# A two-layer cross-attention kernel: the layer-0 product with the weights in float32 instead of three split passes, fewer operations per tile on VectorE and GpSimd, and a new order on every engine

## The diff under test

- `weigh0` is one float32 matmul of the loaded context tile and the normalised weights, instead of three fp32r matmuls.
- `norm0` writes the normalised weights over the exponentials; `p0_high`, `p0_low` and their buffers are gone. The ring of layer-0 weights has 6 places and one for the last tile, where it had 4 and one.
- `sum_weights` makes one addition per tile instead of two.
- The context tiles have two buffers, by the parity of the batch; `x` is loaded from the queue of SyncE.
- `rowmax1` reduces two PSUM banks in one instruction (2 x 402 scores). The last chunk of keys is moved back so that it has 402 keys too. The bias is made by `tensor_scalar`.
- The hardware loop over the pairs is written out, and all four order tables are new. In them the layer-1 projection of a batch comes at the end of a body and no longer at the start of the next.

```diff
 TENSOR_ORDER = (
-    ("project_q1", "b", 0), ("weigh0", "a", 2), ("scores1", "b", 0), ("scores1", "b", 1), ("scores1", "b", 2),
-    ("scores1", "b", 3), ("turn_x", "c", 0), ("weigh0", "a", 3), ("scores0", "a", 7), ("scores0", "a", 8),
...
+    ("scores1", "b", 2), ("scores1", "b", 3), ("turn_x", "c", 0), ("weigh0", "a", 1), ("weigh0", "a", 2),
+    ("scores0", "a", 7), ("turn_x", "c", 1), ("scores1", "b", 4), ("scores1", "b", 5), ("scores1", "b", 6),
+    ("scores1", "b", 7), ("weigh0", "a", 3), ("scores0", "a", 8), ("project_q0", "c", 0), ("weigh0", "a", 4),
+    ("scores1", "b", 8), ("scores1", "b", 9), ("scores1", "b", 10), ("scores1", "b", 11), ("scores0", "a", 9),
...
+    ("exp0", "a", 4), ("exp0", "a", 5), ("norm0", "a", 3), ("x_turned", "c", 0), ("ctx_split", "a", 2),
+    ("exp1", "b", 0), ("exp1", "b", 1), ("x_turned", "c", 1), ("norm0", "a", 4), ("exp0", "a", 6), ("exp0", "a", 7),
+    ("norm0", "a", 5), ("exp1", "b", 2), ("q0_high", "c", 0), ("exp1", "b", 3), ("exp0", "a", 8), ("norm0", "a", 6),
...
+    ("bias_row1", "b", 0), ("q1_low", "b", 0), ("max0", "a", 5), ("ctxT_low", "a", 2), ("rowmax1", "b", 0),
+    ("rowmax1", "b", 1), ("recip0", "a", 4), ("bias1_of", "b", 0), ("recip0", "a", 5), ("xT_low", "c", 0),
+    ("max0", "a", 6), ("max0", "a", 7), ("xT_low", "c", 1), ("rowmax1", "b", 2), ("rowmax1", "b", 3),
...
+    ("sum_weights", "a", 3), ("ctx_low", "a", 2), ("sum_weights", "a", 4), ("sum_weights", "a", 5), ("ctx_low", "a", 3),
+    ("sum_weights", "a", 6), ("sum_weights", "a", 7), ("sum_weights", "a", 8), ("sum_weights", "a", 9),
+    ("sum_weights", "a", 10), ("sum_weights", "a", 11), ("sum_weights", "a", 12), ("rsqrt_var", "a", 0),
+    ("rsqrt_var", "a", 1), ("sum_weights", "c", 1), ("ctx_low", "c", 0), ("sum_weights", "c", 2), ("ctx_low", "c", 1),
+    ("residual1", "a", 0),
...
+    R0 = 6
     def ring0(i):
-        return 4 if i == MT - 1 else i % 4
+        return R0 if i == MT - 1 else i % R0
     def before0(a, i):
-        last = i - 4 if 4 <= i < MT - 1 else (i + 8 - MT if i < 4 else -1)
-        if last < 0 and isinstance(a.n, int) and a.n == 0:
-            return None
-        return MT * a.n + last + 1
+        back, last = (1, i) if i == MT - 1 else ((0, i - R0) if i >= R0 else (1, i + MT - 1 - R0))
+        return None if back and first(a) else (back, last)
+    def summed(n, i):
+        return (MT - 1) * n + max(i, 1)
...
-    chunks = [(c, min(MPAD, c + CHUNK)) for c in range(0, MPAD, CHUNK)]
-    last_lo = chunks[-1][0]
-    assert CHUNK <= BANK and len(chunks) == 4
+    KC = 4
+    last_lo = (KC - 1) * CHUNK
+    chunks = [(c, c + CHUNK) for c in range(0, last_lo, CHUNK)] + [(M - CHUNK, M)]
+    skip = last_lo - (M - CHUNK)
+    assert CHUNK <= BANK and len(chunks) == KC and 0 <= skip < CHUNK
...
-        ctx_sb = sb("ctx_sb", [P, MT, L])
+        ctx_sb = [sb(f"ctx_sb{p}", [P, MT, L]) for p in range(2)]
...
-        p0 = sb("p0", [P, 5, T])
-        p0_hi = sb("p0_hi", [P, 5, T], F32R)
-        p0_lo = sb("p0_lo", [P, 5, T], F32R)
+        p0 = sb("p0", [P, R0 + 1, T])
...
-            with eng.Fori(0, PAIRS) as pair:
+            for pair in range(PAIRS):
                 body(batch(pair, 1), batch(pair, 0), batch(pair, 2))
                 body(batch(pair, 2), batch(pair, 1), batch(pair, 3))
...
             def load_ctx(c, g, after=None):
                 if after is not None:
-                    sp.wait_ge(ctxT_ps, GROUPS * (c.n - 1) + g + 1)
-                    sp.wait_ge(ctx_lo_done, GROUPS * (c.n - 1) + g + 1)
+                    sp.wait_ge(ctx_lo_done, GROUPS * (c.n - 2) + g + 1)
+                    sp.wait_ge(pv0_ps, MT * (c.n - 2) + group(g)[-1] + 1)
                 full = [i for i in group(g) if rows(i) == P]
-                dst = ctx_sb
+                dst = ctx_sb[c.par]
...
-                if a and c:
+                if b and c:
+                    sp.wait_ge(xbias_done, c.n - 1)
+                    load_x(c)
                     for g in range(GROUPS):
                         load_ctx(c, g, after=True)
...
             def weigh0(a, i):
-                pe.wait_ge(p0_lo_done, MT * a.n + i + 1)
-                if i % TB == 0:
-                    pe.wait_ge(ctx_lo_done, GROUPS * a.n + i // TB + 1)
                 if i == 0 and not first(a):
                     pe.wait_ge(at0_lo_done, a.n)
+                pe.wait_ge(norm0_done, MT * a.n + i + 1)
                 m = rows(i)
-                split3(ps_acc0[:], ctx_hi[a.par][0:m, i, :], ctx_lo[a.par][0:m, i, :], p0_hi[0:m, ring0(i), :],
-                       p0_lo[0:m, ring0(i), :], start=(i == 0), stop=(i == MT - 1)).then_inc(pv0_ps, 1)
+                nc.tensor.matmul(ps_acc0[:], ctx_sb[a.par][0:m, i, :], p0[0:m, ring0(i), :], start=(i == 0),
+                                 stop=(i == MT - 1)).then_inc(pv0_ps, 1)
...
                 if i == 0:
+                    if not first(b):
+                        pe.wait_ge(o_done, 2 * b.n)
...
             def weigh1(b, i):
+                if i % TB == 0:
+                    pe.wait_ge(ctx_lo_done, GROUPS * b.n + i // TB + 1)
                 pe.wait_ge(p1T_lo_done, MT * b.n + i + 1)
...
             def ctx_split(a, g):
-                act.wait_ge(ctx_loaded[g], 16 * (a.n + 1))
-                if g == 0 and not (isinstance(a.n, int) and a.n < 2):
+                act.wait_ge(ctx_loaded[a.par][g], 16 * (a.use + 1))
+                if not (isinstance(a.n, int) and a.n < 2):
                     act.wait_ge(pv1_ps, MT * (a.n - 2) + group(g)[-1] + 1)
                 m = rows(group(g)[0])
                 tiles = slice(group(g)[0], group(g)[-1] + 1)
-                nc.scalar.copy(ctx_hi[a.par][0:m, tiles, :], ctx_sb[0:m, tiles, :]).then_inc(ctx_hi_done, 1)
-            def load_x(a, _):
-                if isinstance(a.n, int) and a.n < 2:
-                    return
-                act.wait_ge(xbias_done, a.n - 1)
-                act.dma_start(x_sb[a.par][:], x[bass.ds(a.n, 1)].rearrange("o (t p) e -> p (o t) e", p=P)
-                              ).then_inc(x_loaded[a.par], 16)
+                nc.scalar.copy(ctx_hi[a.par][0:m, tiles, :], ctx_sb[a.par][0:m, tiles, :]).then_inc(ctx_hi_done, 1)
...
             def exp0(a, i):
                 act.wait_ge(s0_read, MT * a.n + i + 1)
-                if (n := before0(a, i)) is not None:
-                    act.wait_ge(p0_lo_done, n)
+                if (held := before0(a, i)) is not None:
+                    back, last = held
+                    act.wait_ge(pv0_ps, MT * (a.n - back) + last + 1)
+                    act.wait_ge(wsum_done, summed(a.n - back, last))
                 m = rows(i)
                 nc.scalar.activation(p0[0:m, ring0(i), :], s0_sb[0:m, (a.par + i) % 2, :], ACT.Exp, bias=min0[0:m, i:i + 1],
                                      scale=-1.0, accum_out=sum0[0:m, i:i + 1]).then_inc(exp0_done, 1)
-            def p0_high(a, i):
+            def norm0(a, i):
                 act.wait_ge(r0_done, MT * a.n + i + 1)
-                if (n := before0(a, i)) is not None:
-                    act.wait_ge(pv0_ps, n)
-                    act.wait_ge(wsum_done, n)
                 m = rows(i)
-                nc.scalar.activation(p0_hi[0:m, ring0(i), :], p0[0:m, ring0(i), :], ACT.Copy, scale=r0[0:m, i:i + 1]
-                                     ).then_inc(p0_hi_done, 1)
+                nc.scalar.activation(p0[0:m, ring0(i), :], p0[0:m, ring0(i), :], ACT.Copy, scale=r0[0:m, i:i + 1]
+                                     ).then_inc(norm0_done, 1)
...
-                    scores = s1_banks(b, t)[:, 0:len(chunks) - 1, 0:CHUNK]
+                    scores = s1_banks(b, t)[:, 0:KC - 1, 0:CHUNK]
                     exps = p1[:, t, 0:last_lo].rearrange("p (k m) -> p k m", m=CHUNK)
                 else:
-                    scores, exps = s1_banks(b, t)[:, len(chunks) - 1, 0:M - last_lo], p1[:, t, last_lo:M]
+                    scores, exps = s1_banks(b, t)[:, KC - 1, skip:CHUNK], p1[:, t, last_lo:M]
...
-            def p0_low(a, i):
-                dve.wait_ge(p0_hi_done, MT * a.n + i + 1)
-                m = rows(i)
-                nc.vector.scalar_tensor_tensor(p0_lo[0:m, ring0(i), :], p0[0:m, ring0(i), :], r0[0:m, i:i + 1],
-                                               p0_hi[0:m, ring0(i), :].bitcast(F32), ALU.mult, ALU.subtract
-                                               ).then_inc(p0_lo_done, 1)
...
             def rowmax1(b, i):
-                t, k = i // len(chunks), i % len(chunks)
-                lo, hi = chunks[k]
-                dve.wait_ge(s1_ps, len(chunks) * TB * b.n + i + 1)
-                nc.vector.tensor_reduce(max1[:, t, k:k + 1], s1_banks(b, t)[:, k, 0:min(hi, M) - lo], AX_X, ALU.max
+                t, k = i // 2, i % 2
+                dve.wait_ge(s1_ps, KC * TB * b.n + KC * t + 2 * k + 2)
+                nc.vector.tensor_reduce(max1[:, t, k:k + 1], s1_banks(b, t)[:, 2 * k:2 * k + 2, 0:CHUNK], AX_XY, ALU.max
```

(69 more changed lines are left out.)

## The computation

```python
# x: (8, 512, 256)   ctx: (8, 1601, 128)
# layer 0
q = x @ Wq + bq;  k = ctx @ Wk + bk;  v = ctx @ Wv + bv
w = softmax(q @ k.T * 256**-0.5, axis=1)     # over the 512 queries
y = w @ v + x
x1 = layernorm(y) * gamma + beta
# layer 1
Q = x1 @ Wq1 + bq1;  K = ctx @ Wk1 + bk1;  V = ctx @ Wv1 + bv1
p = softmax(Q @ K.T * 256**-0.5, axis=-1)    # over the 1601 keys
out = x1 + (p @ V) @ Wo + bo
```

## Baseline

| | |
|---|---|
| measured, median of 3 runs | 582.12 us (580.67 to 584.35) |
| span of the profiled execution | 583.1 us |
| TensorE (PE) busy | 488.3 us, 84%, 2426 instructions |
| VectorE (DVE) busy | 493.2 us, 85%, 1088 instructions |
| ScalarE (ACT) busy | 334.3 us, 57%, 694 instructions |
| GpSimd (POOL) busy | 368.2 us, 63%, 319 instructions |
| chain that ended last | DVE 40%, PE 36%, issue 15%, POOL 4%, ACT 4% |

### Profiler output for the unedited kernel

How to read it: one execution, slowest core, us unless ns; L and a number is a source line. 1 busy time by engine, 2 the same in 40 slices (tenths; PEclk the granted TensorE clock), 3 DMA queues, 4 the chain that set the end, 5 groups by cost and what they waited for, 6 DMA issues and landing times.

```text
span 583.1 us, 8934 instructions
## 1 busy us (share of the span) xinstructions
PE 488.3 (84%) x2426; PEld 397.4 (68%) x2426; DVE 493.2 (85%) x1088; ACT 334.3 (57%) x694; POOL 368.2 (63%) x319
## 2 busy tenths in 40 slices
PE   8679477898789987898889987898978986799777
PEld 8466355786578865786567865686767865677665
DVE  2577689889997988889998999889997999778864
ACT  3546634685457843785566843785546834573362
POOL 0377968757595848767695848767586758753400
PEclk9879868999989987999999988999999988899989
DMA  8110002000300004000210004000120001000101
GB/s 238 36 37 2 0 20 73 2 1 3 106 23 2 2 2 129 1 0 3 86 41 0 2 1 129 1 0 3 53 74 0 2 0 37 1 0 2 36 1 37
DMA packets 23900, 17.25 MB, mean 30 GB/s; under 512 B 1055, under 2 KB 23854, under 8 KB 23854
## 3 DMA queue, kind: packets, MB, share of 16 engines
q1 hardware_dynamic: 20682, 13.64, 7.9%
q10 hardware_dynamic: 3172, 3.15, 1.7%
HBM read 12.59 MB, written 4.19 MB: 29 GB/s over the span
## 4 chain that ended last, share of the span: by engine, by line
DVE 40%; PE 36%; issue 15%; POOL 4%; ACT 4%; DVEq 1%; ACTq 0%; POOLq 0%
DVE p_lo L851 6%; PE ps_s L407 6%; DVE p1T_lo L858 5%; PE ps_s L409 4%; PE ps_s L408 4%; DVE max L926 4%; PE ps_l L407 4%; PE ps_s L513 4%; PE ps_l L409 4%; PE ps_l L408 4%; DVE xr L912 3%; DVE xr L873 3%; DVE bias L937 3%; DVE s_sb L839 3%; DVE xhat L904 2%
## 5 line engine op out<-in xcount | busy, mean ns | idle before, releaser
L1037 POOL TENSOR_TENSOR wsum<-wsum,p_lo 128x512 f32<-128x512 f32 x96 | 131.7, 1372 | 107.0 <-DVE p_lo L851 103.7
L1039 POOL TENSOR_TENSOR wsum<-wsum,p_hi 128x512 f32<-128x512 f32 x96 | 128.2, 1336 | 7.5
L707 ACT ACTIVATE p<-s_sb,min 128x512 f32<-128x512 f32 (+1 forms) x104 | 75.0, 722 | 70.2 <-DVE min L839 70.2
L851 DVE SCALAR_TENSOR_TENSOR p_lo<-p,r,p_hi 128x512 fp32r<-128x512 f32 (+1 forms) x104 | 103.6, 1008 | 2.0 <-ACT p_hi L716 2.0
L839 DVE CUSTOM_DVE_ANT_0 s_sb<-ps_l,cb 128x512 f32<-128x512 f32 (+1 forms) x104 | 70.4, 682 | 17.4 <-PE ps_l L409 13.6
L716 ACT ACTIVATE p_hi<-p,r 128x512 fp32r<-128x512 f32 (+1 forms) x104 | 74.8, 726 | 15.3 <-DVE r L846 10.4
L746 ACT ACTIVATE p<-ps_s,bias 128x1206 f32<-128x1206 f32 (+1 forms) x60 | 55.3, 925 | 47.5 <-DVE bias L937 47.4
L926 DVE TENSOR_REDUCE max<-ps_s 128x1 f32<-128x402 f32 x120 | 65.3, 570 | 19.0 <-PE ps_s L409 18.7
L407 PE MATMUL ps_s<-ctxT_hi,qw_lo 128*128 128x402 f32 x120 | 47.7, 398 | 35.9 <-DVE qw_lo L918 23.0
L858 DVE TENSOR_TENSOR p1T_lo<-ps_s,p1T_hi 128x512 fp32r<-128x512 f32 (+1 forms) x104 | 68.3, 679 | 8.9 <-ACT p1T_hi L754 8.9
L754 ACT CAST p1T_hi<-ps_s 128x512 fp32r<-128x512 f32 (+1 forms) x104 | 58.5, 586 | 22.3 <-PE ps_s L513 17.9
(11 more groups left out here) (163 smaller groups left out, 1113.1 us busy)
## 6 DMA issues: line engine op xcount, KB each, us to landing
ctx_sb<-in_ctx_dram SPq DMA_DIRECT2D x24, 256.0 KB, 3.9
out_dram<-y_res SPq DMA_DIRECT2D x16, 256.0 KB, 2.8
x_sb<-in_x_dram ACTq DMA_DIRECT2D x6, 512.0 KB, 3.5
x_sb<-in_x_dram SPq DMA_DIRECT2D x2, 512.0 KB, 4.9
p<-in_L_xattn_Wq_dram SPq DMA_DIRECT2D x2, 256.0 KB, 3.4
ctx_sb<-in_ctx_dram SPq DMA_DIRECT2D x8, 32.5 KB
p<-in_L_xattn_Wk_dram SPq DMA_DIRECT2D x2, 128.0 KB, 3.8
p<-in_L_xattn_Wv_dram SPq DMA_DIRECT2D x2, 128.0 KB, 3.4
```

Source lines behind the costliest of these rows:

```text
L707: nc.scalar.activation(p0[0:m, ring0(i), :], s0_sb[0:m, (a.par + i) % 2, :], ACT.Exp, bias=min0[0:m, i:i + 1], scale=-1.0, accum_out=sum0[ ...
L851: nc.vector.scalar_tensor_tensor(p0_lo[0:m, ring0(i), :], p0[0:m, ring0(i), :], r0[0:m, i:i + 1], p0_hi[0:m, ring0(i), :].bitcast(F32), AL ...
L1037: nc.gpsimd.tensor_tensor(total, total, lo, ALU.add).then_inc(wsum_part, 1)
L1039: nc.gpsimd.tensor_tensor(total, total, hi, ALU.add).then_inc(wsum_done, 1)
```

## Forecast, written ahead of the run

VectorE was taken to bound the kernel before and TensorE after. From 582 us, 33 us came off over seven periods and 10 us in the fill, giving 539 us, 80% between 518 and 562.

## Timing with the edit

New time over old: 0.898, so faster.

The changed kernel takes 523.81 us (median of 4 runs, 521.65 to 525.76) against 581.39 us for the kernel before. The ratio is 0.898, with a 95% interval of 0.893 to 0.904.

The account below looks back on a forecast made before the run.

Parts of the forecast that it names:

- The fill: Before the first layer-1 projection: one GpSimd addition fewer on 12 tiles saves up to 16 us, of which 10 counted.
- The limit before was VectorE: Steady state of the kernel before: VectorE sets the pace, working about 60 us of each 64.7 us period.
- TensorE takes over as the limit: Steady state after: TensorE needs 56 us a batch at the full clock, VectorE about 45, so TensorE limits.
- The float32 product costs a little more than three split passes: Layer-0 product on TensorE: a tile costs 0.84 us instead of 0.69, adding 2 us a batch.
- The period of about 60 us: Steady state, with layer-norm waits and half-clock stretches: 4.7 us less than now, 33 us over seven periods.
- The other side: Slower case: new order makes TensorE idle and fall to half clock more often, ending at 605 us; chance of slower 0.04.

## Review

### Why the prediction was right, and too cautious

The main cause of the gain is the low part that VectorE no longer makes, 104 instructions of 1.01 us. With work of the same form and price put back on VectorE and nothing else changed, the new kernel takes 581.8 us against 581.4 before: the whole gain of 58 us is lost. With the order tables of before around the new operations, and the work at its old places, it costs 29 us (537.9 against 567.3 us), and the other 14 us up to the kernel before belong to all the other changes of operations and buffers together. Taken back one at a time from the kernel after, the order tables are worth 14 us and an addition per tile on GpSimd 18 us. With four of the six middle bodies as a hardware loop again it took 526.7 us, 3 us more or nothing. These figures don't add up to 58 us; what each change is worth depends on which others are in.

Two terms recur below. The fill is the time until the first batch's layer-1 projection starts, and a period is the time from one batch's to the next one's.

**The limit before was VectorE: right.** The forecast had VectorE set the pace of the steady state. In one old period of 64.7 us VectorE was busy 61.1; in the new one of 58.5 us it is busy 45.6 (forecast: 60 and 45). But busy time is not the whole of it. With the work put back, a period was 65.5 us long although VectorE was busy only 86% of it (56.1 us in one period). Engines here work through fixed orders: of the 51 us by which the profiled execution grew, TensorE was idle for 41, and 15.6 of these are waits for the low part of layer 1's query, which VectorE makes (18.8 us in all, then 34.4). So an instruction that nothing waits for delays the hand-offs behind it. TensorE kept 64% of the chain of waits there, so this was not the old kernel's state again. In the old order tables the same work took VectorE's share of the chain from 16% to 47%.

**TensorE takes over as the limit: right.** The forecast counted 56 us of products a batch at the full clock, and TensorE is busy 55.9 of 58.5 us. 84% of the chain of waits is TensorE, where it was 36%.

**The float32 product costs a little more than three split passes: right as a step.** The forecast, worked out from record lengths, was 0.84 us against 0.69 a tile; the chain shows 0.86 against 0.70. The Trainium skill says in "FP8 and Floating Point Precision", TensorE Precision Notes, that true float32 takes four passes through the array; 0.86 us is 3.7 times the 0.23 us of one fp32r matmul of the same 512 columns, so the trace comes near that. That this price is paid one to one in the time is not shown: with three fp32r passes in its place the period fell by 0.9 us where 13 tiles should save 2.1, and the time by about 1% (518.2 us), within the uncertainty.

**The period of about 60 us: mis-sized by 1.5 us.** The forecast put 4 us a batch for TensorE's waits at the layer norm and its slow clock on top of the 56. It is 2.5 us. Seven periods gave 43.2 us where 33 were counted; 10 of the 15 us that the forecast was too high are here.

**The fill: mis-sized by 7.4 us.** The forecast counted 10 us for one addition fewer on 12 tiles, of at most 16, because VectorE and ScalarE were thought to be close behind GpSimd. The fill fell by 17.4 us, from 92.3 to 74.9. Before, its chain alternated between GpSimd's two additions (start, length, what):

```profile
59.17 1.30 POOL wsum L1037
60.54 1.61 POOL wsum L1039
62.28 1.84 POOL wsum L1037
64.19 1.30 POOL wsum L1039
```

These are about 3.2 us a tile. After, from 40 to 75 us, 75% of the chain is matmuls of layer 0 on TensorE, and no addition is in it. With a second addition put back on GpSimd the fill grew by 8.0 us (the added one takes 1.06 us where the removed one took 1.34), with the old order tables by 7.1, and with the work back on VectorE by 3.0. So the forecast's mechanism held and its 10 us for the addition was near; what it left out of the fill was the order and the low part.

**The order tables: worth more than nothing.** The forecast gave them no term. With the old tables and the new operations the kernel takes 537.9 us, 14 us more. The new operations alone land almost on the forecast: 537.9 us for 539, a fill of 82.0 us for the 82.3 that it implies, and a period of 59.1 us for 60. The tables are what it lacked.

**The other side did not come.** The forecast feared more idling and a slower clock on TensorE. Its mean granted clock is 0.967 where it was 0.944, and it is idle for 8% of the span instead of 16%.

Not settled: how the 29 us that the work on VectorE costs in the old tables becomes 58 in the new ones. In the old ones it stood at the old places, in the new ones behind each reciprocal; that it stood at a worse place there is likely and was not tried. The latency that the low part had added ahead of the product was not measured by itself. It is one of the changes that together make the 14 us above, and a main part for it is unlikely: the list of who waited for the low part (L851) in the trace of before has TensorE once, 4.1 us at a weight load, and GpSimd's additions for the rest (engine, line, us in total, times):

```profile
  POOL wsum L1037: 103.7, 57
  POOL wsum L1034: 21.8, 1
  PEld ps_l L407: 4.1, 1
```

### What to carry to other kernels

When one engine is busy in more than nine tenths of a period, look for a whole instruction per tile on it that another engine with room can make unnecessary, even at a higher price there: 0.16 us more per tile on TensorE bought 1.01 us on VectorE. Read the price of a matmul from the steps of the chain and not from its record, which here is about 0.17 us longer. And size the fill by its own chain, since its limit was another engine (GpSimd) than that of the steady state.

### What the hardware showed beside this

VectorE slows threefold beside GpSimd on some operations and not at all on others. One step is the same work in both kernels (ns min/median/max), the bias row from SBUF (L912, then L902), first before and then after:

```profile
L912 DVE CUSTOM_DVE_ANT_0 xr<-xhat,u_gamma,c_const x32: 473/972/1490, 90.7 to 544.6; 128x256 f32<-128x256 f32 x32
```

```profile
L902 DVE CUSTOM_DVE_ANT_0 xr<-xhat,u_gamma,c_const x32: 465/1471/1499, 75.7 to 485.4; 128x256 f32<-128x256 f32 x32
```

The timeline of the kernel after shows the two engines in turn, VectorE first (start, length, engine, line):

```profile
310.47 1.49 DVE L902 CUSTOM_DVE_ANT_0 xr<-xhat,u_gamma,c_const 128x256 f32<-128x256 f32 x1
...
311.89 1.48 DVE L902 CUSTOM_DVE_ANT_0 xr<-xhat,u_gamma,c_const 128x256 f32<-128x256 f32 x1
...
313.31 1.47 DVE L902 CUSTOM_DVE_ANT_0 xr<-xhat,u_gamma,c_const 128x256 f32<-128x256 f32 x1
```

```profile
310.32 1.36 POOL L1023 TENSOR_TENSOR wsum<-p 128x512 f32<-128x512 f32 x1 [7.27 <-ACT p L713]
311.64 1.45 POOL L1014 TENSOR_TENSOR ctx_lo<-ctx_sb,ctx_hi 128x512 fp32r<-128x512 f32 x1
313.06 1.44 POOL L1026 TENSOR_TENSOR wsum<-wsum,p 128x512 f32<-128x512 f32 x1
```

An operation that takes 0.47 us when it meets nothing takes 1.48 here, and each one ends just after an operation of GpSimd does. The step that reads PSUM is untouched: `max0` takes 680 ns in the median before (L839) and 684 after (L836), with at most 694 in both. The Trainium skill says in "SBUF — State Buffer", Who interferes with whom, that the pair of SBUF ports that the two engines share is an exclusive lock, and that a VectorE instruction with two inputs in SBUF contends with a GpSimd instruction that reads SBUF. This trace agrees: the bias row has two such inputs, and each slow one lasts for a whole GpSimd operation. The old low part, with two inputs in SBUF as well, took 745 ns in the median but 1008 in the mean. One of them ran from 102.86 to 104.22 us and ended 0.55 us after a GpSimd addition that had begun before it. The new order did not escape it: the four bias rows stand on the chain from 310 to 314.8 us, ahead of the query's low part, and TensorE then idles for 2.6 us, until 315.6. With the old tables and the new operations the same step took 536 ns in the mean, against 1103 after. This is the one gap in that period. In the 3.1 us behind it TensorE's mean granted clock is 0.74 (stretch, length, busy us and instructions of PE, PEld, DVE, ACT and POOL, the clock, DMA share, GB/s):

```profile
308.90:315.60 6.70, 4.06 (x16) 2.05 (x14) 6.45 (x14) 4.35 (x10) 5.28 (x4) 1.00 0.83 249
315.60:318.70 3.10, 3.10 (x13) 2.96 (x14) 2.05 (x4) 1.43 (x3) 3.09 (x5) 0.74 0.28 69
```

Part of that stretch is at the lower level, 1.2 GHz: on the chain a matmul of 402 columns advances by 0.18 us up to 317.1 us, and by 0.33 us from there to 318.7.
